# Row scores of a causal attention as four column tiles of 32 queries, in five units and three visits per step

## The chip, the cores and the metric

One core of one Trainium2 chip runs the whole program. The metric is the device time of one execution in microseconds (us); lower is better. Before the change it is 334.55 us, the median of 3 runs (334.45 to 335.13).

## What is computed

A transformer block on x of 2 x 512 x 512 (batch, tokens, width), in FP32, with attention and feed-forward side by side:

```python
xn = layernorm(x)
q = (xn @ wq.T + bq)            # 32 heads of 16
k, v = xn @ wk.T + bk, xn @ wv.T + bv     # one head of keys and values, shared
scores = where(causal, q @ k.T / sqrt(16), -inf)
attn = softmax(scores) @ v
hidden = silu(octonion_ternary(xn, w_gate)) * octonion_ternary(xn, w_up)   # 1366 wide, padded to 8 x 170
out = x + attn @ wo.T + bo + octonion_ternary(hidden, w_down)
```

`octonion_ternary` is a linear layer whose weights are rounded to -1, 0, 1 times a scale and expanded by a sign table into a full matrix.

## The kernel before, in words

The program is written engine by engine: each engine has one function with its instructions in their final order, and semaphores tie them together. No scheduler moves anything. The order on TensorE (PE) is the nest of loops at the end of its function, with small tables of numbers that say what is put in at which place.

Up to about 137 us the kernel loads, normalises, projects queries, keys and values, and runs the gate and up projections (`hidden` on PE, L851, in groups of 16 matmuls of 512 columns). After that comes the attention loop: the 64 (batch, head) pairs are handled as NG = 16 groups of GH = 4 heads, over 512 queries and 512 keys. Step k of the loop (k = 0 to 16) works on three groups at once:

- **column scores** of group k (`scores_by_column`, L931): ten blocks s = 0 to 9 of 128 keys x (4 heads x 128 queries), one matmul of 512 columns each. ScalarE (ACT) takes the exponential of each (L503) out of one of two PSUM banks, 4 and 5 in turn, so block s has to wait until the exponential of block s - 2 is done. The row maxima of the queries are already inside this product, as two extra rows of the stacked queries (98 rows instead of 96).
- **row scores** of group k + 2 (`scores_by_row`, L905 and L909): the same scores with queries on the partitions, made only so that VectorE (DVE) can take the maximum along each row (`maxima`, L685). Queries and keys are split into bfloat16 parts, so the product has 96 rows. L905 is a matmul with an identity that writes the causal mask onto the diagonal blocks; L909 adds the scores on top.
- **weighted sums** of group k - 1 (`weighted_sums`, L942) at s = 3: the stationary operand is `v` with 32 columns, so each of the four heads writes its own 32 partitions of one PSUM bank.

In between go the down projection (`down`, L882, two matmuls at a time at the places of DOWN_EVEN and DOWN_ODD) and, from step 12, the output projection (`project_out`, L959, FP32).

The row scores of a group come in six units (table UNITS, placed by UNIT_AT at s = 0, 2, 3, 5, 7, 9). A unit is a tile of 128 queries with 2 or 4 heads and all keys that the tile can see: (t + 1) x 128. Units alternate between two pairs of banks (0, 1 and 2, 3), and a unit waits for the maxima of the unit before the last (`rows_used`). Groups 0 and 1 are done early, one unit after each of the last twelve `hidden` groups (ROWS_AT), in banks 4 to 7.

When all maxima of a group are there, DVE splits them into two bfloat16 parts (`split_maxima`, L693, L695), PE transposes them (`turn_maxima`, L918, at s = 3 of a step), DVE copies the result (`copy_maxima`, L702), and SyncE (SP) stores it to DRAM and loads it again as two rows of the stacked queries (`load_maxima`, L250, L252). The column scores of the next step wait for that load. DVE also turns the weighted sums and their reciprocals (`turn_sums`, L708, L710; `turn_means`, L715) and adds the down projection to x (`add_down`, L667).

## Time and profile before

| what | us |
|---|---|
| median of 3 runs (334.45 to 335.13) | 334.55 |
| time of the profiled execution | 333.03 |
| its span in the profile | 331.3 |
| PE busy in the span | 318.6 |
| DVE busy | 223.7 |
| ACT busy | 162.7 |
| POOL (GpSimd) busy | 102.0 |
| row scores, scores proper (L909), 256 matmuls, busy | 56.2 |
| row scores, mask (L905), 176 matmuls, busy | 43.0 |
| row maxima (L685), 96 reductions, busy | 98.6 |

The span is the profiled execution from its first to its last instruction. Matmuls are pipelined: a record of PE shows the life of a matmul, and the records of neighbours overlap, so how fast PE works is read from the distance of their starts, not from their durations. PEld is the loading of the stationary operand, which runs beside PE. The names in the rows are the program's tensors: `ps` is PSUM, `raw` and `early` and `mgu` are buffers that are used again (the stacked queries lie in `raw`, the probabilities in `early` and `mgu`), `negm` holds the negated maxima.

### The profile page before, as it was taken

What the parts mean: (1) busy time and instruction counts of PE and PEld (TensorE: products, weight loads), DVE (VectorE), ACT (ScalarE), POOL (GpSimd) and SP (SyncE); (2) the same over time, 40 slices, a digit from 0 to 9 for tenths busy, and PEclk for the clock granted to TensorE, in tenths of its full rate; (3) what the DMA queues carried; (4) which work ended last, traced back from release to release, by engine and by line L of the source; (5) the groups of instructions that cost most, each with busy time, mean ns of one, the idle gap of its engine ahead of it and who ended that gap; (6) DMA issues with size and microseconds to landing.
All of it is one profiled execution on the core that took longest, in us unless ns stands there. A gap on an engine that the chain in (4) does not pass through costs nothing.

```text
span 331.3 us, 5087 instructions
## 1 busy us (share of the span) xinstructions
PE 318.6 (96%) x1909; PEld 153.8 (46%) x1909; DVE 223.7 (68%) x376; ACT 162.7 (49%) x284; POOL 102.0 (31%) x137
## 2 busy tenths in 40 slices
PE   6899999998999999899999999999999999999995
PEld 2544444444554445444545445545554454444441
DVE  4679984996455765776787687768876886851224
ACT  1526278757533333654555446544645464453420
POOL 4110003848444444432223213312332232222220
PEclk9999999999999999999999999999999999999999
DMA  8961000263100000010111011001101110000003
GB/s 251 383 220 35 32 32 33 81 184 117 35 0 3 0 0 4 0 32 22 50 49 32 23 50 50 26 28 50 49 15 39 49 36 17 34 3 33 35 33 127
DMA packets 16825, 18.94 MB, mean 57 GB/s; under 512 B 3969, under 2 KB 13185, under 8 KB 16801
## 3 DMA queue, kind: packets, MB, share of 16 engines
q1 hardware_dynamic: 15984, 18.06, 17.1%
q10 hardware_dynamic: 816, 0.56, 0.5%
q8 instruction: 15, 0.25, 0.3%
q14 instruction: 10, 0.07, 0.1%
HBM read 13.23 MB, written 5.37 MB: 56 GB/s over the span
## 4 chain that ended last, share of the span: by engine, by line
PE 77%; DVE 11%; issue 4%; ACT 2%; DMA 2%; SPq 2%; POOL 1%; POOLq 0%; DVEq 0%; ACTq 0%
PE ps L851 16%; PE ps L942 10%; PE ps L882 9%; PE ps L931 9%; PE ps L909 9%; PE ps L785 8%; PE ps L959 7%; DVE negm L685 6%; PE ps L905 4%; PE ps L791 2%; SPq L243 2%; DVE xnT L715 1%; DMA x_sb<-x 1%; PE ps L776 1%; PE ps L868 1%
## 5 line engine op out<-in xcount | busy, mean ns | idle before, releaser
L685 DVE TENSOR_REDUCE negm<-ps 128x4 f32<-128x1024 f32 (+2 forms) x96 | 98.6, 1037 | 21.3 <-PE ps L909 21.3
L851 PE MATMUL ps<-xhl,mgu 128*128 128x512 f16 (+1 forms) x352 | 78.9, 379 | 0.0
L503 ACT ACTIVATE mgu<-ps 128x512 f32<-128x512 f32 x80 | 47.3, 597 | 43.5 <-PE ps L931 42.0
L503 ACT ACTIVATE early<-ps 128x512 f32<-128x512 f32 x80 | 47.2, 596 | 41.4 <-PE ps L931 39.9
L931 PE MATMUL ps<-raw,kstack 98*128 98x512 bf16 x160 | 59.7, 380 | 0.1
L909 PE MATMUL ps<-kstack,raw 96*128 96x256 bf16 (+3 forms) x256 | 56.2, 299 | 0.0
L882 PE MATMUL ps<-mdT,hbuf 128*128 128x512 f16 (+1 forms) x176 | 52.4, 378 | 0.0
L851 PEld LDWEIGHTS ps<-xhl,mgu 128*128 128x128 f16 (+1 forms) x352 | 34.5, 99 | 38.5 <-issue 0.6
L905 PE MATMUL ps<-maskq,identb 128*128 128x128 bf16 (+2 forms) x176 | 43.0, 244 | 3.8 <-DVE negm L685 3.6
L344 POOL TENSOR_SCALAR_AFFINE_SELECT mgu<-mgu 128x512 f32<-128x512 f32 x32 | 20.3, 635 | 65.8 <-ACT mgu L503 65.6
L344 POOL TENSOR_SCALAR_AFFINE_SELECT early<-early 128x512 f32<-128x512 f32 x32 | 20.3, 634 | 63.5 <-ACT early L503 63.3
L324 POOL TENSOR_TENSOR hbuf<-hid,hbuf 128x512 f16<-128x512 f32 (+1 forms) x22 | 26.8, 1218 | 36.4 <-ACT hbuf L460 36.3
L646 DVE SCALAR_TENSOR_TENSOR gated<-ps,sig 128x512 f32<-128x512 f32 (+1 forms) x22 | 15.1, 689 | 26.8 <-ACT sig L453 26.8
L909 PEld LDWEIGHTS ps<-kstack,raw 96*128 96x128 bf16 x256 | 23.7, 98 | 18.2
L959 PE MATMUL ps<-wo_sb,xnT 128*128 128x512 f32 x64 | 31.4, 595 | 0.7 <-DVE xnT L715 0.7
L460 ACT ACTIVATE hbuf<-hid 128x512 f16<-128x512 f32 (+1 forms) x22 | 13.8, 628 | 29.4 <-DVE hid L652 29.4
L785 PE MATMUL ps<-xnT,early 128*128 128x512 f32 x64 | 28.2, 595 | 0.0
L905 PEld LDWEIGHTS ps<-maskq,identb 128*128 128x128 bf16 x176 | 16.9, 98 | 20.4 <-DVE negm L685 8.7
L931 PEld LDWEIGHTS ps<-raw,kstack 98*128 98x128 bf16 x160 | 15.4, 96 | 22.7 <-issue 7.9
L708 DVE STREAM_TRANSPOSE sig<-ps 128x512 f32<-128x512 f32 x16 | 11.5, 717 | 18.3 <-PE ps L942 18.3
L882 PEld LDWEIGHTS ps<-mdT,hbuf 128*128 128x128 f16 (+1 forms) x176 | 16.8, 98 | 11.1
L453 ACT ACTIVATE sig<-ps,gscale 128x512 f32<-128x512 f32 (+1 forms) x22 | 15.0, 681 | 9.2 <-PE ps L851 9.2
(92 smaller groups left out, 306.2 us busy)
## 6 DMA issues: line engine op xcount, KB each, us to landing
raw<-q_parts SPq DMA_DIRECT2D x96, 64.0 KB, 2.3
q_parts<-hbuf SPq DMA_DIRECT2D x8, 256.0 KB, 2.3
out<-x_sb SPq DMA_DIRECT2D x8, 256.0 KB, 2.0
early<-wqT SPq DMA_DIRECT2D x1, 1024.0 KB, 7.8
x_sb<-x SPq DMA_DIRECT2D x2, 512.0 KB, 11.9
wo_sb<-woT SPq DMA_DIRECT2D x1, 1024.0 KB, 15.7
q_parts<-hbuf SPq DMA_DIRECT2D x8, 128.0 KB, 1.7
raw<-wg SPq DMA_DIRECT2D x1, 680.0 KB, 9.6
```

Source lines behind the costliest of these rows:

```text
L324: nc.gpsimd.tensor_tensor(hbuf[0:rows, 1, m, cols], hid[0:rows, b, :], hbuf[0:rows, 0, m, cols], ALU.subtract).then_inc(hlo_ready, 1)
L344: nc.gpsimd.affine_select(out=corner, in_=corner, compare_op=ALU.is_ge, fill=0.0, base=0, pattern=[[0, GH], [1, P]], channel_multiplier=-1 ...
L503: nc.scalar.activation(dst, ps[:, 4 + s % 2, :].rearrange("p (h q) -> p h q", h=GH), ACT.Exp, scale=float(HD) ** -0.5).then_inc(exp_ready, 1)
L685: nc.vector.tensor_reduce(negm[:, g % 2, heads[0]:heads[-1] + 1, t], src, axis=AX.X, op=ALU.max, negate=True).then_inc(rows_used, 1)
L785: last = nc.tensor.matmul(ps[:, Q_BANK + m, :], wq_sb[:, c, m * P:(m + 1) * P], xnT[:, c, b * T:(b + 1) * T], start=c == 0, stop=c == DC - 1)
L851: last = nc.tensor.matmul(ps[0:rows, bank, :], w[:, c, m * P:m * P + rows], xh[:, c, t], start=c == 0 and h == 0, stop=c == DC - 1 and h == 1)
L882: last = nc.tensor.matmul(ps[:, DOWN_BANK, :], hbuf[0:rows, h, m, tile * P:(tile + 1) * P], mdT[0:rows, m, :], start=m == 0 and h == 0, st ...
L905: nc.tensor.matmul(diag, identb[:], maskq[:].unsqueeze(1).to_broadcast([P, per, P]), start=True, stop=False, skip_group_check=True)
L909: last = nc.tensor.matmul(ps[:, bank, a * keys:(a + 1) * keys], qstack[0:BANDS, at_q:at_q + P], kstack[0:BANDS, (g // GB) * T:(g // GB) * ...
L931: nc.tensor.matmul(ps[:, 4 + s % 2, :].rearrange("p (h q) -> p h q", h=GH), kstack[:, at_k:at_k + P], qs[:, :, t * P:(t + 1) * P], start=T ...
L942: last = nc.tensor.matmul(ps[h * VW:(h + 1) * VW, SUMS_BANK, kc * P:T], v_sb[:, g // GB * TT + kc, :], probs[g % 2][:, at:at + WIDTH[kc]], ...
L959: last = nc.tensor.matmul(ps[:, bank, :], attnT[:, c, t * P:(t + 1) * P], wo_sb[:, c, :], start=c == 0, stop=c == DC - 1, skip_group_check ...
```

## The change

The row scores are cut differently. A block is now a pair of query tiles of only 32 queries (QB = 32, 16 such tiles), and one tile of 32 queries of all four heads fills the 128 partitions of a PSUM bank: head h is a matmul with 32 stationary columns that writes partitions 32 h to 32 h + 31. The even tile of block a goes to one bank and the odd one to its neighbour; they see 32 (2a + 1) and 32 (2a + 2) keys. The mask is a matmul of 64 or 32 columns with a stationary `pick` of 32 columns (an identity of 32) instead of 128 or more columns with an identity of 128.

There are five units, (blocks 3 and 2), (4 and 1), (6 and 0), (7), (5), in banks 0-1, 0-1, 2-3, 0-1, 2-3. They are made in three visits per step, at s = 0 (the first), s = 3 (two) and s = 6 (two). Groups 0 and 1 are made in three visits each, after every second `hidden` group. FREE says for which unit's maxima each waits. The transposed maxima of groups 1 and later go to bank 4, one of the two of the column scores, so `turn_maxima` waits for the exponential of block 2, and column block 4 waits for the copy (`mt_read`). DVE takes a maximum per block (two reductions in a unit of two blocks), and copies the transposed maxima ahead of the second unit. `negm` has 16 columns as before; the stores and loads of the maxima have another layout in DRAM, with runs of 64 bytes in the store and 1,024 in the load instead of 256 and 4,096.

```diff
-UNITS = [(1, (0, 1, 2, 3), 2), (0, (0, 1, 2, 3), 4), (2, (0, 1), 1), (2, (2, 3), 1), (3, (0, 1), 1), (3, (2, 3), 1)]
+QB = 32
+NQ = T // QB
+UNITS = [(0, ((3, 0), (2, 8 * QB))), (0, ((4, 0), (1, 10 * QB))), (2, ((6, 0), (0, 14 * QB))), (0, ((7, 0),)), (2, ((5, 0),))]
 NU = len(UNITS)
-UNIT_AT = {0: 0, 2: 1, 3: 2, 5: 3, 7: 4, 9: 5}
+FREE = [-1, 1, 0, 2, 3]
+VISITS = [(0,), (1, 2), (3, 4)]
+TURN_BANKS = [7] + [4] * (NG - 1)
+VISIT_AT = {0: 0, 3: 1, 6: 2}
...
             def maxima(g, n):
...
+                first, blocks = UNITS[n]
+                bank = 4 * (g < EARLY) + first
+                for a, col in blocks:
+                    keys = 2 * QB * (a + 1)
+                    last = nc.vector.tensor_reduce(negm[:, g % 2, 2 * a:2 * a + 2], ps[:, bank:bank + 2, col:col + keys],
+                                                   axis=AX.X, op=ALU.max, negate=True)
+                last.then_inc(rows_used, 1)
...
             def scores_by_row(g, n):
...
-                if g or n >= 2:
-                    pe.wait_ge(rows_used, NU * g + n - 1)
-                if g >= 1 and n == 3:
-                    pe.wait_ge(mt_read, g)
...
+                if NU * g + FREE[n] > 0:
+                    pe.wait_ge(rows_used, NU * g + FREE[n])
+                if g == 1 and n == 2:
+                    pe.wait_ge(mt_read, 1)
+                first, blocks = UNITS[n]
+                bank = 4 * (g < EARLY) + first
+                for a, col in blocks:
+                    end = col + 2 * QB * (a + 1)
+                    for odd in range(2):
+                        for h in range(GH):
+                            nc.tensor.matmul(ps[h * QB:(h + 1) * QB, bank + odd, end - (2 - odd) * QB:end], pick[:],
+                                             maskq[:, 0:(2 - odd) * QB], start=col == 0, stop=False, skip_group_check=True)
+                for a, col in blocks:
+                    for odd in range(2):
+                        keys = QB * (2 * a + odd + 1)
+                        for h in range(GH):
+                            at_q = (g % SLOTS) * GW + h * T + keys - QB
+                            last = nc.tensor.matmul(ps[h * QB:(h + 1) * QB, bank + odd, col:col + keys], qstack[0:BANDS, at_q:at_q + QB],
+                                                    kstack[0:BANDS, (g // GB) * T:(g // GB) * T + keys],
+                                                    start=False, stop=True, skip_group_check=True)
                 last.then_inc(rows_ready, 1)
...
             def turn_maxima(g):
                 pe.wait_ge(mparts_ready, g + 1)
-                if g == NG - 1:
-                    pe.wait_ge(rows_used, NU * NG)
+                if g:
+                    pe.wait_ge(exp_ready, NBLK * (g - 1) + MAXIMA_AT)
...
             def scores_by_column(g, s):
...
+                if s == MAXIMA_AT + 1 and g + 1 < NG:
+                    pe.wait_ge(mt_read, g + 2)
```

**How the instructions stand.** On PE at s = 3 of a step in the middle of the loop, before (L931 column scores, L905 mask, L909 row scores, L918 the turned maxima, L942 weighted sums):

```order
L931 MATMUL ps<-raw,kstack 128x512 [waits exp_ready]
L905 MATMUL ps<-maskq,identb 128x128 [waits rows_used]
L909 MATMUL ps<-kstack,raw 128x384
L905 MATMUL ps<-maskq,identb 128x128
L909 MATMUL ps<-kstack,raw 128x384
L918 MATMUL ps<-identb,mparts 32x128 [waits mparts_ready]
L942 MATMUL ps<-mgu,v_sb 32x512 [waits turned_ready,sel_ready,exp_ready]
```

and now, at the same block (L956 column scores, L923 mask, L930 row scores):

```order
L956 MATMUL ps<-raw,kstack 128x512 [waits exp_ready]
L923 MATMUL ps<-maskq,pick 32x64 [waits rows_used]
L923 MATMUL ps<-maskq,pick 32x64 x3
L923 MATMUL ps<-maskq,pick 32x32 x4
L923 MATMUL ps<-maskq,pick 32x64 x4
L923 MATMUL ps<-maskq,pick 32x32 x4
L930 MATMUL ps<-kstack,raw 32x288 x4
L930 MATMUL ps<-kstack,raw 32x320 x4
L930 MATMUL ps<-kstack,raw 32x96 x4
L930 MATMUL ps<-kstack,raw 32x128 x4
L923 MATMUL ps<-maskq,pick 32x64 [waits rows_used]
```

Two matmuls of each kind have become sixteen for the first unit of the visit, in fours that write the four quarters of the partitions; a second unit of the same size follows before the maxima are turned.

On PE at the end of step 4 and the start of step 5, before (L882 is the down projection):

```order
L882 MATMUL ps<-mdT,hbuf 128x512 x2
L931 MATMUL ps<-raw,kstack 128x512 [waits exp_ready] x2
L905 MATMUL ps<-maskq,identb 128x128 [waits rows_used]
L909 MATMUL ps<-kstack,raw 128x512
L905 MATMUL ps<-maskq,identb 128x128
L909 MATMUL ps<-kstack,raw 128x512
L931 MATMUL ps<-raw,kstack 128x512 [waits exp_ready,mrow_ld1]
L905 MATMUL ps<-maskq,identb 128x2x128 [waits rows_used,stack_ld1]
L909 MATMUL ps<-kstack,raw 128x256 x2
```

and now (L899 is the down projection):

```order
L899 MATMUL ps<-mdT,hbuf 128x512 x2
L956 MATMUL ps<-raw,kstack 128x512 [waits exp_ready]
L899 MATMUL ps<-mdT,hbuf 128x512 x2
L956 MATMUL ps<-raw,kstack 128x512 [waits exp_ready] x2
L956 MATMUL ps<-raw,kstack 128x512 [waits exp_ready,mrow_ld1]
L923 MATMUL ps<-maskq,pick 32x64 [waits rows_used,stack_ld1]
L923 MATMUL ps<-maskq,pick 32x64 x3
L923 MATMUL ps<-maskq,pick 32x32 x4
L923 MATMUL ps<-maskq,pick 32x64 x4
L923 MATMUL ps<-maskq,pick 32x32 x4
L930 MATMUL ps<-kstack,raw 32x224 x4
```

The last unit has moved away from between column block 9 and block 0 of the next step; three column blocks stand in a row.

On DVE in one step, before (L685 maxima, L702 copy, L708 and L710 the turned sums, L667 the down projection added):

```order
L685 TENSOR_REDUCE negm<-ps 128x4 [waits rows_ready] x2
L702 COPY mrows<-ps 32x128 [waits mrow_st1,mt_ready]
L685 TENSOR_REDUCE negm<-ps 128x2 [waits rows_ready]
L708 STREAM_TRANSPOSE sig<-ps 128x512 [waits mean_ready,pv_ready]
L710 RECIPROCAL rden<-sig 128x16 [waits turned_ready]
L685 TENSOR_REDUCE negm<-ps 128x2 [waits rows_ready] x2
L667 SCALAR_TENSOR_TENSOR x_sb<-ps,fscale,x_sb 128x512 [waits down_ready]
L685 TENSOR_REDUCE negm<-ps 128x2 [waits rows_ready]
```

and now (L692 maxima, L710 copy, L716 and L718 the turned sums):

```order
L692 TENSOR_REDUCE negm<-ps 128x2 [waits rows_ready]
L692 TENSOR_REDUCE negm<-ps 128x2
L710 COPY mrows<-ps 32x128 [waits mrow_st1,mt_ready]
L692 TENSOR_REDUCE negm<-ps 128x2 [waits rows_ready]
L692 TENSOR_REDUCE negm<-ps 128x2
L692 TENSOR_REDUCE negm<-ps 128x2 [waits rows_ready]
L692 TENSOR_REDUCE negm<-ps 128x2
L716 STREAM_TRANSPOSE sig<-ps 128x512 [waits mean_ready,pv_ready]
L718 RECIPROCAL rden<-sig 128x16 [waits turned_ready]
L692 TENSOR_REDUCE negm<-ps 128x2 [waits rows_ready] x2
```

Six reductions have become eight, and the copy stands behind the first unit.

## Rows read from the trace of the kernel before

**Rows 1.** The page, parts 1 and 2: busy time and granted clock

```profile
PE 318.6 (96%) x1909; PEld 153.8 (46%) x1909; DVE 223.7 (68%) x376; ACT 162.7 (49%) x284; POOL 102.0 (31%) x137
...
PEclk9999999999999999999999999999999999999999
```

**Rows 2.** Windows over three steps: each engine's busy time, TensorE clock, DMA share, GB/s

```profile
161.81:173.24 11.43, 11.35 (x90) 5.59 (x86) 8.46 (x12) 5.99 (x11) 3.13 (x5) 1.00 0.13 36
173.24:184.07 10.83, 10.83 (x88) 5.40 (x84) 8.53 (x12) 5.97 (x10) 3.12 (x5) 1.00 0.15 40
184.07:195.54 11.47, 11.07 (x89) 5.43 (x84) 8.70 (x13) 5.86 (x10) 3.13 (x5) 1.00 0.14 37
```

**Rows 3.** The chain that ended last, three pieces: start, us, what

```profile
13.26 6.87 PE ps L785 x16
...
93.64 3.46 PE ps L851 x16
...
150.90 2.15 PE ps L942 x32
```

**Rows 4.** Timeline of PE at 186.8: start, us, instruction (the starts give the pace)

```profile
187.04 0.22 PE L905 MATMUL ps<-maskq,identb 128*128 128x128 bf16 x1
187.10 0.33 PE L909 MATMUL ps<-kstack,raw 96*128 96x384 bf16 x1
187.26 0.22 PE L905 MATMUL ps<-maskq,identb 128*128 128x128 bf16 x1
```

**Rows 5.** Timeline of PEld inside one set of weighted sums

```profile
184.31 0.14 PEld L942 LDWEIGHTS ps<-mgu,v_sb 128*32 128x32 f32 x4 [0.29 <-issue]
```

**Rows 6.** Line L798, the narrowest matmuls: durations, first and last start

```profile
57.35 0.66 PE L798 MATMUL ps<-identf,early 16*128 16x16 f32 x8
```

**Rows 7.** Timeline of PE around 194 to 195.4

```profile
193.99 0.38 PE L931 MATMUL ps<-raw,kstack 98*128 98x512 bf16 x1
194.76 0.23 PE L905 MATMUL ps<-maskq,identb 128*128 128x128 bf16 x1 [0.39 <-DVE negm L685]
...
195.06 0.33 PE L909 MATMUL ps<-kstack,raw 96*128 96x384 bf16 x1
195.31 0.23 PE L918 MATMUL ps<-identb,mparts 128*32 128x128 bf16 x1
```

**Rows 8.** Timeline of PE over one set of weighted sums

```profile
183.85 2.37 PE L942 MATMUL ps<-mgu,v_sb 128*32 128x512 f32 x32
186.16 0.39 PE L931 MATMUL ps<-raw,kstack 98*128 98x512 bf16 x1
```

**Rows 9.** Waits over the three steps: us in total, times, longest

```profile
PEld ps L905 <- DVE negm L685: 1.9, 3, 0.9
```

**Rows 10.** Timeline of PE at 189.8 to 190.9

```profile
189.78 0.59 PE L931 MATMUL ps<-raw,kstack 98*128 98x512 bf16 x2
...
190.93 0.38 PE L931 MATMUL ps<-raw,kstack 98*128 98x512 bf16 x1
```

**Rows 11.** Timeline of ACT at the same place

```profile
190.19 1.08 ACT L503 ACTIVATE early<-ps 128x512 f32<-128x512 f32 x2 [0.61 <-PE ps L931]
```

**Rows 12.** Groups of L685 over the three steps: busy us, mean ns | idle before

```profile
L685 DVE TENSOR_REDUCE negm<-ps 128x2 f32<-128x1024 f32 x6 | 7.3, 1224 | 3.1 <-PE ps L909 3.1
...
L685 DVE TENSOR_REDUCE negm<-ps 128x4 f32<-128x512 f32 x3 | 2.0, 675 | 0.0
```

**Rows 13.** Timeline of PE as the attention loop starts

```profile
139.54 0.38 PE L931 MATMUL ps<-raw,kstack 98*128 98x512 bf16 x1
141.44 0.23 PE L905 MATMUL ps<-maskq,identb 128*128 128x128 bf16 x1 [1.52 <-DVE negm L685]
...
142.15 0.39 PE L931 MATMUL ps<-raw,kstack 98*128 98x512 bf16 x1
```

**Rows 14.** DMA of the maxima: issues, KB each, median us to landing

```profile
minus_maxima<-mrows SPq DMA_DIRECT2D x16, 8.0 KB, 1.3
```

**Rows 15.** Timeline of SP in the step at 184: the load of the maxima

```profile
185.71 0.24 SPq L252 DMA_DIRECT2D raw<-minus_maxima  x1
```

More of the change, by code:

```diff
@@ L52 @@
 MDT_AT = {6: (0, 3), 7: (3, 6), 8: (6, 9), 9: (9, MF)}
-ROWS_AT = {10 + NU * g + n: (g, n) for g in range(EARLY) for n in range(NU)}
-MAXIMA_EARLY = {18: 0}
+ROWS_AT = {10 + 2 * (len(VISITS) * g + v): (g, v) for g in range(EARLY) for v in range(len(VISITS))}
+MAXIMA_EARLY = {17: 0}
 BY_ACT = (2, 3)
@@ L62 @@
 DOWN_STEPS = 3 * NT // 2
-DOWN_ADDED = {3 * j + a: (2 * j + b - 1, n) for j in range(NT // 2) for a, b, n in ((1, 1, 4), (3, 2, 2))}
+DOWN_ADDED = {3 * j + a: (2 * j + b - 1, n) for j in range(NT // 2) for a, b, n in ((1, 1, 2), (3, 2, 0))}
 MAXIMA_AT = 3
@@ L731, in _ @@
                     if B * m + b in ROWS_AT:
-                        g, n = ROWS_AT[B * m + b]
-                        maxima(g, n)
-                        if n == NU - 1:
+                        g, v = ROWS_AT[B * m + b]
+                        for n in VISITS[v]:
+                            maxima(g, n)
+                        if v == len(VISITS) - 1:
                             split_maxima(g)
@@ L743, in _ @@
             for k in range(NG + 1):
-                for n in range(NU):
-                    if k + EARLY < NG:
-                        maxima(k + EARLY, n)
-                    if n == 1 and k + 1 < NG:
-                        copy_maxima(k + 1)
-                    if k in DOWN_ADDED and DOWN_ADDED[k][1] == n:
-                        add_down(DOWN_ADDED[k][0])
-                    if n == 2 and k > DOWN_STEPS:
-                        add_output(k - DOWN_STEPS - 1)
-                    if n == 2 and k:
-                        turn_sums(k - 1)
-                if k + EARLY < NG:
+                rows, down_added = k + EARLY < NG, DOWN_ADDED.get(k)
+                if rows:
+                    maxima(k + EARLY, 0)
+                if down_added and down_added[1] == 0:
+                    add_down(down_added[0])
+                if k > DOWN_STEPS:
+                    add_output(k - DOWN_STEPS - 1)
+                if k + 1 < NG:
+                    copy_maxima(k + 1)
+                if rows:
+                    maxima(k + EARLY, 1)
+                    maxima(k + EARLY, 2)
+                if k:
+                    turn_sums(k - 1)
+                if rows:
+                    maxima(k + EARLY, 3)
+                    maxima(k + EARLY, 4)
+                if down_added and down_added[1]:
+                    add_down(down_added[0])
+                if rows:
                     split_maxima(k + EARLY)
@@ L895, in scores_by_row @@
                     pe.wait_ge(stack_ld[g % 2], 16 * len(PAIRS) * (g // 2 + 1))
-                if g or n >= 2:
-                    pe.wait_ge(rows_used, NU * g + n - 1)
-                if g >= 1 and n == 3:
-                    pe.wait_ge(mt_read, g)
-                t, heads, per = UNITS[n]
-                keys = (t + 1) * P
-                for at in range(len(heads) // per):
-                    bank = 4 * (g < EARLY) + 2 * (n % 2) + at
-                    diag = ps[:, bank, 0:per * keys].rearrange("p (h k) -> p h k", h=per)[:, :, keys - P:keys]
-                    nc.tensor.matmul(diag, identb[:], maskq[:].unsqueeze(1).to_broadcast([P, per, P]),
-                                     start=True, stop=False, skip_group_check=True)
-                    for a in range(per):
-                        at_q = (g % SLOTS) * GW + heads[at * per + a] * T + t * P
-                        last = nc.tensor.matmul(ps[:, bank, a * keys:(a + 1) * keys], qstack[0:BANDS, at_q:at_q + P],
-                                                kstack[0:BANDS, (g // GB) * T:(g // GB) * T + keys],
-                                                start=False, stop=a == per - 1, skip_group_check=True)
```

63 lines of the change are left out of this document (31 added, 32 removed).

## Prediction

> **What bounds the kernel now.** I read the profile's page first. PE is busy 318.6 of 331.3 us, and its granted clock is full, 2.4 GHz, in every slice [rows 1]. But records of PE overlap, so busy does not mean full. The windows over three steps of the attention loop come next: 33.73 us for three, 11.24 a step, with PE busy in nearly all of it, DVE in 8.5 and ACT in 5.9 [rows 2]. The three steps stand for the twelve or so of their kind. The pace comes from starts: 16 matmuls of 512 columns take 3.46 us, 0.216 each or 0.422 ns per column [rows 3]; two neighbours of 128 and 384 columns start 0.06 and 0.16 apart, the same per column [rows 4]. The work of three steps at that pace is 30 column blocks (6.5), 44 down matmuls (9.5), the row scores (3 x 3.03, below) and the weighted sums (3 x 2.15) [rows 3], 31.5 of 33.73. So PE streams over 93% of the time, and what it does not stream is a little each of three things: waits of the row scores for DVE, waits of the column scores for ACT, and gaps where PE goes over to matmuls with 32 stationary columns and back. The change touches all of these. A column that leaves PE is time won; DVE is waited for in places, not on average.
>
> **Step 1, columns.** A group of 4 heads streams 4 x 1,280 = 5,120 columns of scores and 2,048 of mask, 7,168 in 27 matmuls: 3.03 us. Now it has 32 sets of four matmuls, one per head, that write different partitions. The widths of the 16 score sets are 32, 64, ... 512, together 4,352; the masks are 8 sets of 64 and 8 of 32, together 768. If the four of a set run abreast this is 5,120 columns, 2.16 us; one after another it is 20,480, 8.65 us. The weighted sums tell which. They are 16 matmuls of the same form, four heads x 1,280 columns in FP32. An FP32 matmul of 512 columns is recorded as two, each of 6.87/16 = 0.43 us [rows 3], so one after another they would take 4 x 2.5 x 0.86 = 8.6 us. The row says 2.15 [rows 3]. They run abreast, exactly fourfold, so I take 2.16.
>
> **Step 2, narrow sets.** The narrowest set with 32 stationary columns in the trace is far wider than 32 columns (0.0135 us) or 64 (0.027). Lower bound: streaming alone, nothing added. Upper bound: the narrowest matmuls in the trace, eight of 16 columns; their starts span 0.66 - 0.21 us of the last one, 0.064 apart [rows 6]; were every one of 128 to cost that, a group would take 8.2 us. Nearest is the loading inside the weighted sums: four loads of 0.11 us each fit into 0.14 [rows 5], so four pairs of load and matmul are issued within about 0.03. I take 0.03 for each set of 64 columns or less. There are 18, nine of each width: 9 x 0.0165 + 9 x 0.003 = 0.18. With a few ns per set for the rest (0.07), a group takes 2.4 us and **saves 0.63**.
>
> **Step 3, changes of form.** In the trace L909 with 384 columns (0.16 us) starts at 195.06 and L918 with 32 stationary columns at 195.31 [rows 7]: 0.09 us are lost on the way in. On the way out, 2.31 us lie between the start of the sums and the next column block [rows 8]; 2.15 is streaming and 0.03 the issue of a set, so about 0.13 is lost. A step has one way in and out now, at s = 3. With three visits it has three, since the second visit joins the sums: four more crossings, 4 x 0.11 = **+0.45** a step. The Trainium skill (TensorEngine Tiling, Key Properties) says that a change of tiling mode, unlike a change of tile, drains the engine; the trace agrees, with the 0.09 here.
>
> **Step 4, waits for DVE.** In three steps the mask matmuls wait three times for maxima, 1.9 us of PEld in all [rows 9]. Part of that lies beside the streaming of the column block before: at 194.76 the matmul starts 0.77 after the block, of which 0.22 is streaming, so 0.55 of the 0.9 is lost [rows 7, 9]. Scaled, 0.3 a step. Now a unit's bank is asked for again three blocks later or more: unit 1 waits for unit 0 of the visit before, unit 3 for unit 1, unit 4 for unit 2, and the first of the next step for unit 3. Between visits 1 and 2 lie the sums and three blocks (over 4 us), and DVE needs 1.2 + 1.4 for units 1 and 2. DVE's sum hardly moves: two outputs of 512 elements each take 1.224 us, four of 128 0.675 [rows 12], which is 1.07 ns per element and 0.13 fixed. 4,608 elements in 8 reductions give 6.0 us against 6.2. I take the waits as gone: **-0.3**. If that cover is gone they come back, rival C.
>
> **Step 5, waits for ACT.** Block s needs the exponential of s - 2. From the rows: block at 189.78, exponential from 190.19, 0.60 long, and the block that needs it at 190.93 [rows 10, 11]: 1.15 from start to start. Here stood two blocks, one unit and no down matmul, and 0.18 was lost. Now the unit at s = 9 is gone, and also those at 2, 5 and 7. Between blocks 7 and 9 lie two blocks (0.43) and one down pair (0.43), so 0.29 is lost in each step; at the end of every third step blocks 8, 9 and 0 stand alone, 0.43 more. The other places are filled by downs, visits or sums. 3 x 0.29 + 0.43 - 0.18 over three steps: **+0.37**.
>
> Steps 1 to 5 give -0.63 + 0.45 - 0.30 + 0.37 = -0.11 for steps 1 to 11, -1.2 us. In steps 12 and 13 output projections stand between the blocks, and step 5 falls away: 2 x -0.48 = -1.0. Step 14 has no visit, so the turn of the maxima now waits for exponential 2: +0.4.
>
> **Start of the loop.** In step 0 PE stands still from 139.54 + 0.22 to 141.44 since DVE is behind with the last early unit [rows 13]. The early groups now end one `hidden` group sooner, and unit 1 needs unit 0 alone: -1.7. Against it, column block 4 has no sums before it in this step and waits for the copied maxima (about +0.5), and exponentials pace blocks 2 and 3 (+0.2): **-1.0**.
>
> **Early groups.** Two groups save 2 x 0.63; six visits add 12 crossings, 1.3: 0. **The maxima's DMA.** The store lands after 1.3 us [rows 14] and will have 64-byte runs. The load goes out at 185.95 and is needed at 190.93 [rows 10, 15], so even twice the time stays hidden: 0. The queue of SP is in the same order. One more constant on POOL at the start is ready well before anything uses it: 0.
>
> Sum: -1.2 - 1.0 + 0.4 - 1.0 = -2.8 us, 333.0 to 330.2 in the profiled execution. The median of the runs is 1.5 above that execution, so I forecast 334.55 - 2.8 = **331.8 us**.
>
> **Rivals.** *A, narrow sets cost more (slower).* The sum rests on 0.03 us per narrow set. There are 18 x 16 = 288 of them, so 0.01 more each eats the whole gain, and 0.06 gives +8.6, 340.4 us. For it: 128 loads of 32 columns per group instead of 27, each close behind the other, a thing that no row shows. Against it: the issue inside the sums. Chance 0.20. *B, narrow matmuls are not abreast at all.* Each is issued alone, at the pace of rows 6: 8.2 - 2.4 more per group, +93, about 425 us. The fourfold sums speak against it. Chance 0.04. The Trainium skill (TensorEngine Tiling, Instruction Overhead) says that a matmul of one column takes as long as one of some 60, and advises against tiling where the free dimension is small; an estimate from that page, 25 ns for each of four, is 0.1 per narrow set and +20 us. *C, DVE's waits move instead of going (slower).* Visits hand over two units at once, and on DVE the copy of the maxima now stands ahead of unit 1: DVE stands still until PE has turned them, and units 1 to 4, the turned sums, add_down and the split queue behind it. If PE finds one unit of each step unread, as now, 0.3 stays: 13 x 0.3 = +3.9, 335.7 us. It decides once DVE starts unit 1 over 2 us after the visit. Chance 0.16. *D, ACT is not waited for* (the 1.15 shrinks because blocks come sooner one after another): -4 more, 327.8 us. Chance 0.10. *My forecast:* 0.50.
>
> **Numbers.** A measurement tells 0.2%, 0.67 us, from no change. Faster: D, and 0.85 of the forecast's 0.50, 0.52. Same: 0.12, from the forecast's edge and a small A or C. Slower: 0.36. The range reaches from D to the 0.06 of A, 327.5 to 340.5; B, the dearer half of A and anything below D are left out.
>
> **What would show it.** Right: the three visits take 0.5, 1.1 and 0.9 us on PE and the steps about 11.1; rows of PEld before the column blocks show waits for ACT at block 9; none for DVE before the masks; PE starts column block 4 of the first step about a microsecond sooner. Wrong: visits of over 3 us together (A), starts of the narrow matmuls 0.06 apart (B), masks waiting for L692 (C), no wait at block 9 (D).

## The result and the profile after

The changed kernel takes **328.84 us**, the median of 4 runs (328.63 to 329.05), where the kernel before took 334.50 in 4 runs beside it (333.10 to 335.13). The ratio is 0.9836, with a 95% interval of 0.9805 to 0.9868. That is faster by 5.7 us, where 2.8 was forecast. The two profiled executions stand 4.3 apart (333.03 and 328.77), their spans 331.3 and 327.0.

The page of the changed kernel, its part on busy times, then the clock over the span, then groups:

```profile
PE 315.8 (97%) x3525; PEld 144.8 (44%) x3525; DVE 211.4 (65%) x408; ACT 161.1 (49%) x284; POOL 102.0 (31%) x139
...
PEclk9999999999999999999999999999999999999999
...
L692 DVE TENSOR_REDUCE negm<-ps 128x2 f32<-128x512 f32 (+7 forms) x128 | 89.0, 744 | 19.5 <-PE ps L930 19.5
```

Against [rows 1], PE has 1,616 matmuls more and 2.8 us less of busy time. DVE has 32 reductions more and 12 us less. Neither difference is the gain, since PE's records overlap and DVE is not full. Where the time went is read from the windows between the starts of the weighted sums, the same three steps as in [rows 2]:

```profile
161.00:172.02 11.02, 10.98 (x192) 5.04 (x187) 8.46 (x15) 5.86 (x10) 3.13 (x5) 1.00 0.13 33
172.02:182.60 10.58, 10.54 (x189) 4.82 (x185) 7.08 (x13) 5.86 (x10) 3.13 (x5) 1.00 0.18 48
182.60:193.69 11.09, 10.70 (x189) 4.90 (x185) 8.01 (x15) 5.87 (x10) 3.12 (x5) 1.00 0.14 37
```

Three steps take 32.69 us instead of 33.73: 0.35 less for each in this stretch. The chain of waits gives the whole loop, since each step has one set of weighted sums on it (start, us, what):

```profile
149.91 2.15 PE ps L967 x32
...
270.08 2.15 PE ps L967 x32
...
291.51 2.27 PE ps L967 x32
```

Before, these sets started at 150.90 [rows 3], 273.96 and 295.80. So the first is 0.99 earlier. But 0.31 of this does not come from the change: the long run of `hidden` groups begins that much earlier in this execution, and no row scores stand ahead of it. The chain of the kernel before, then that of the changed one:

```profile
77.38 3.45 PE ps L851 x16
```

```profile
77.07 3.45 PE ps L868 x16
```

In after_half_max, whose program is the same as the changed kernel's up to there, this piece stands at 77.60, so it moves from one execution to the next. The change's own part of the 0.99 is 0.68.

The eleven steps from the first set to the twelfth take 120.17 instead of 123.06, which is 2.89 less (0.26 a step). The next two take 21.43 instead of 21.84 (0.41 less). From the set at 291.51 to the end of the span nothing differs, 35.5 us in both. Together 4.3 us, the distance of the two profiled executions, 4.0 of them behind the start of the `hidden` groups. The other 1.4 us of the 5.7 are in none of these segments; the section on before_third finds them.

The timeline of PE shows the three visits (s = 6, s = 0 and s = 3, in the order of time):

```profile
175.42 0.38 PE L956 MATMUL ps<-raw,kstack 98*128 98x512 bf16 x1
175.73 0.23 PE L923 MATMUL ps<-maskq,pick 128*32 128x64 bf16 x8
175.79 0.59 PE L930 MATMUL ps<-kstack,raw 96*32 96x480 bf16 x8
176.21 0.22 PE L923 MATMUL ps<-maskq,pick 128*32 128x64 bf16 x8
176.27 0.48 PE L930 MATMUL ps<-kstack,raw 96*32 96x352 bf16 x8
176.68 0.60 PE L899 MATMUL ps<-mdT,hbuf 128*128 128x512 f16 x2
...
178.86 0.38 PE L956 MATMUL ps<-raw,kstack 98*128 98x512 bf16 x1
179.17 0.28 PE L923 MATMUL ps<-maskq,pick 128*32 128x64 bf16 x16
179.29 0.53 PE L930 MATMUL ps<-kstack,raw 96*32 96x224 bf16 x16
179.75 0.39 PE L956 MATMUL ps<-raw,kstack 98*128 98x512 bf16 x1
...
181.37 0.28 PE L923 MATMUL ps<-maskq,pick 128*32 128x64 bf16 x16
...
182.38 0.22 PE L941 MATMUL ps<-identb,mparts 128*32 128x128 bf16 x1
...
188.36 0.81 PE L956 MATMUL ps<-raw,kstack 98*128 98x512 bf16 x2
189.52 0.38 PE L956 MATMUL ps<-raw,kstack 98*128 98x512 bf16 x1 [0.35 <-ACT early L514]
```

Four sets of masks (16 matmuls) go out between 179.17 and 179.29: **0.03 us a set**, as taken in step 2. The last column block before a visit has 0.31 to the next start instead of 0.216, so the way in costs 0.10. Unit 0 lies between 179.17 and 179.75, with 0.47 of work and 0.11 for the way out. The visits at s = 3 and s = 6 hold 1.01 (181.37 to 182.38) and 0.85 (175.73 to 176.68, less the 0.10). Together 2.33 us, where 2.4 was forecast. The last two rows show the new waits for ACT. Blocks 8 and 9 are two records within 0.81, so block 9 starts 0.43 after block 8, 0.21 more than the pace. Block 0 of the next step starts 0.73 after block 9, 0.51 more.

### The profile page after: what moved, and what is told of

It reads as the page before. It is cut to its first block, busy times and chain, and to the rows that moved or that the text cites. A ratio compares the mean times of both kernels' runs of the same rounds, so it can differ in the third digit from the quotient of the medians.

```text
span 327.0 us, 8370 instructions
## 1 busy us (share of the span) xinstructions
PE 315.8 (97%) x3525; PEld 144.8 (44%) x3525; DVE 211.4 (65%) x408; ACT 161.1 (49%) x284; POOL 102.0 (31%) x139
## 4 chain that ended last, share of the span: by engine, by line
PE 83%; ACT 4%; issue 4%; DVE 3%; DMA 2%; SPq 2%; POOL 1%; POOLq 0%; DVEq 0%; ACTq 0%
PE ps L868 17%; PE ps L899 12%; PE ps L956 11%; PE ps L967 10%; PE ps L930 9%; PE ps L802 8%; PE ps L984 7%; PE ps L923 4%; PE ps L808 2%; SPq L250 2%; DMA x_sb<-x 1%; PE ps L793 1%; ACT early L514 1%; PE ps L885 1%; DMA q_parts<-hbuf 1%
## 5 line engine op out<-in xcount | busy, mean ns | idle before, releaser
L692 DVE TENSOR_REDUCE negm<-ps 128x2 f32<-128x512 f32 (+7 forms) x128 | 89.0, 744 | 19.5 <-PE ps L930 19.5
L514 ACT ACTIVATE early<-ps 128x512 f32<-128x512 f32 x80 | 46.5, 596 | 41.7 <-PE ps L956 39.9
L514 ACT ACTIVATE mgu<-ps 128x512 f32<-128x512 f32 x80 | 46.5, 596 | 40.6 <-PE ps L956 38.8
L956 PE MATMUL ps<-raw,kstack 98*128 98x512 bf16 x160 | 58.5, 382 | 2.9 <-ACT mgu L514 1.0
L899 PE MATMUL ps<-mdT,hbuf 128*128 128x512 f16 (+1 forms) x176 | 52.6, 380 | 0.0
L930 PE MATMUL ps<-kstack,raw 96*32 96x224 bf16 (+15 forms) x1024 | 40.7, 277 | 0.0
L956 PEld LDWEIGHTS ps<-raw,kstack 98*128 98x128 bf16 x160 | 15.4, 96 | 35.4 <-issue 12.9
L923 PEld LDWEIGHTS ps<-maskq,pick 128*32 128x32 bf16 x1024 | 14.3, 95 | 22.7 <-issue 15.7
L899 PEld LDWEIGHTS ps<-mdT,hbuf 128*128 128x128 f16 (+1 forms) x176 | 15.7, 98 | 18.2 <-issue 3.7
L930 PEld LDWEIGHTS ps<-kstack,raw 96*32 96x32 bf16 x1024 | 20.3, 94 | 3.3
L923 PE MATMUL ps<-maskq,pick 128*32 128x64 bf16 (+1 forms) x1024 | 20.6, 187 | 0.6 <-DVE hid L663 0.6
L967 PE MATMUL ps<-early,v_sb 128*32 128x512 f32 (+3 forms) x256 | 18.9, 433 | 0.0
```

Of the source, the lines that this page charges most:

```text
L514: nc.scalar.activation(dst, ps[:, 4 + s % 2, :].rearrange("p (h q) -> p h q", h=GH), ACT.Exp, scale=float(HD) ** -0.5).then_inc(exp_ready, 1)
L692: last = nc.vector.tensor_reduce(negm[:, g % 2, 2 * a:2 * a + 2], ps[:, bank:bank + 2, col:col + keys], axis=AX.X, op=ALU.max, negate=True)
L899: last = nc.tensor.matmul(ps[:, DOWN_BANK, :], hbuf[0:rows, h, m, tile * P:(tile + 1) * P], mdT[0:rows, m, :], start=m == 0 and h == 0, st ...
L923: nc.tensor.matmul(ps[h * QB:(h + 1) * QB, bank + odd, end - (2 - odd) * QB:end], pick[:], maskq[:, 0:(2 - odd) * QB], start=col == 0, sto ...
L930: last = nc.tensor.matmul(ps[h * QB:(h + 1) * QB, bank + odd, col:col + keys], qstack[0:BANDS, at_q:at_q + QB], kstack[0:BANDS, (g // GB) ...
L956: nc.tensor.matmul(ps[:, 4 + s % 2, :].rearrange("p (h q) -> p h q", h=GH), kstack[:, at_k:at_k + P], qs[:, :, t * P:(t + 1) * P], start=T ...
```

## The experiments

The kernel before ran beside the experiments each time: 334.35 us with the first four, 334.52 with the next four, 334.52 with the last four. Ratios are against it. "Steps" below are the eleven between the first and the twelfth set of weighted sums, read from the chain as above.

### before_again: the kernel before, unchanged

The question was whether the 1.5 us between the first profile and the median are waits that vary from one execution to the next (Theory W).

> The kernel before, unchanged, profiled again. Theory W (waits for DVE vary): its runs spread over 1 us or more, and where this profiled execution differs from the first in time, the difference lies in the idle time of the masks behind the maxima (L905 behind L685), 3.4 us of matmul starts in the loop in the first trace. Rival R (the extra gain is columns and the forecast's error is in the pace of the narrow matmuls): the two traces agree in those waits within 0.3 us, and the spread comes from the start or the end of the program.

Measured: 333.04 us (332.85 to 335.04, 12 runs), ratio 0.9994 (0.9973 to 1.0015). Its profile, of 333.06 us, has every step and every wait as in the first. What varies is the clock: seven of the twelve runs took 332.85 to 333.06 us at a mean granted clock of 1.00, five took 334.57 to 335.04 at 0.995, and none lies between. The idea of varying waits falls. So does the other half of Rival R, that the spread comes from the start or the end of the program: before_third, below, shows it in the middle.

### before_half_max: DVE's waits taken out of the kernel before

```diff
-                    src = ps[:, banks, 0:per * keys].rearrange("p b (h k) -> p (b h) k", h=per)
+                    src = ps[:, banks, 0:per * keys].rearrange("p b (h k) -> p (b h) k", h=per)[:, :, 0:keys // 2]
...
-                    src = ps[:, banks, 0:keys]
+                    src = ps[:, banks, 0:keys // 2]
```

The maxima leave out the second half of each block's keys; PE, ACT and the order stay. DVE becomes faster by 41 us over the kernel.

> The kernel before, with each maximum taken over the first half of the keys only: PE does the same, DVE's reductions fall from 6.2 to some 3.5 us a step. The output can differ in rounding, since the maxima are only a stabiliser. Theory W: the waits of the masks for DVE vanish, 0.28 us a step and the 1.7 us stall at the start of the loop: about 5 us less than before in the same chip's runs, 329 us, and the spread shrinks to some 0.4 us. Rival R: DVE was waited for only beside other limits, and the kernel gains under 2 us, since the exponentials and the crossings take the place.

Measured: **328.4 us** (328.38 to 328.43, 5 runs), ratio 0.983 (0.9807 to 0.9852); 329 was expected if the waits vanish. The steps take 120.55 us: 2.51 less than before, 0.23 each. The two steps behind them gain 0.85 together, and the start of the loop 1.2. PE's timeline there, where the kernel before stands still until 141.44 [rows 13]:

```profile
139.54 0.38 PE L931 MATMUL ps<-raw,kstack 98*128 98x512 bf16 x1
140.32 0.23 PE L905 MATMUL ps<-maskq,identb 128*128 128x128 bf16 x1 [0.40 <-DVE negm L685]
```

What follows: waits for DVE cost the kernel before 0.23 us a step, 0.85 in the two steps behind the eleven and 1.2 at the loop's start. Their loss alone is worth as much as the whole change. That the fourfold matmuls, the crossings and the waits for ACT nearly cancel one another is a subtraction; no run has one of them alone.

### after_half_max: the same in the changed kernel

```diff
-                    last = nc.vector.tensor_reduce(negm[:, g % 2, 2 * a:2 * a + 2], ps[:, bank:bank + 2, col:col + keys],
+                    last = nc.vector.tensor_reduce(negm[:, g % 2, 2 * a:2 * a + 2], ps[:, bank:bank + 2, col:col + keys // 2],
```

It too leaves the second half of the keys out of the maxima.

> The changed kernel with the same halved reductions. Theory W: no mask waits for DVE in it any more, so nothing is gained but at the start of the loop: 0 to 0.4 us. Rival C of the prediction (the waits have moved): 1 us or more is gained.

Measured: 329.02 us (328.61 to 329.20, 5 runs), ratio 0.9845 (0.9822 to 0.9869). The steps take 120.17 us, exactly as in the changed kernel. A DVE with 37 us less to do gains nothing, so no wait for it is left on the path of the steps: rival C is not in this kernel.

### no_masks: the mask matmuls dropped

```diff
-                            nc.tensor.matmul(ps[h * QB:(h + 1) * QB, bank + odd, end - (2 - odd) * QB:end], pick[:],
-                                             maskq[:, 0:(2 - odd) * QB], start=col == 0, stop=False, skip_group_check=True)
...
-                        keys = QB * (2 * a + odd + 1)
+                        keys = 2 * QB * (a + 1)
...
-                                                    start=False, stop=True, skip_group_check=True)
+                                                    start=col == 0, stop=True, skip_group_check=True)
```

This leaves the causal mask out of the row maxima alone (the even tile is widened, so that every column read is written). A maximum that only keeps the exponentials in range may be taken over more keys: softmax is the same with any subtracted constant.

> The changed kernel without the mask matmuls: the even tile of a block sees as many keys as the odd one, and the maxima run over all keys of the block, also up to 63 later ones. Left out: the causal mask in the maxima, which only stabilise the exponentials. 16 of 32 sets of a group go (768 columns), 8 get 32 columns more. If a narrow set costs 0.03 us, as in the trace, 16 x 0.030 - 8 x 0.0135 = 0.37 us a group and 5.9 us in 16 groups, 323 us; if PE's gain is then given back in waits for exponentials, 3 us or less. If the masks were hidden or cheaper than they look, under 2 us.

Measured: 323.84 us (323.34 to 323.96, 5 runs), ratio 0.9693 (0.9667 to 0.9718), 5.0 us below the changed kernel, where 5.9 was expected. The steps take 116.41 us, 0.34 less each. With a set of narrow matmuls at 0.03 it would be 0.37: the sets dropped are 16 in a group, 0.48, and eight sets are wider by 32 columns (8 x 0.0135 = 0.11). The 0.34 measured makes a set 0.028. The rest of the miss lies outside the steps and was not followed up.

### third_visit_at_7: the third visit one block later

```diff
-VISIT_AT = {0: 0, 3: 1, 6: 2}
+VISIT_AT = {0: 0, 3: 1, 7: 2}
```

The new wait for ACT at block 9 would be filled by work that PE has anyhow.

> The changed kernel with the third visit at column block 7 instead of 6, nothing else. Theory E (the columns' gain is given back in waits for exponentials): block 9 no longer waits (0.20 in each of 12 steps of the trace), while the three bare blocks at the end of every third step wait longer (0.73 in one place before, about 0.72 now): 2.0 to 2.4 us less than the changed kernel, about 326.6. Rival (the wait at block 9 is covered by later slack, or DVE's maxima of the later visit are then late): no change or slower.

Measured: 331.63 us (331.22 to 331.87, 6 runs), ratio 0.9928 (0.9906 to 0.9951): **slower** than the changed kernel by 2.8. The steps take 122.52 us, 0.21 more each. PE's waits over the whole kernel (us in total, times, longest) name what came in place of ACT:

```profile
PEld ps L923 <- DVE negm L692: 10.3, 15, 1.4
...
PE ps L923 <- DVE negm L692: 3.3, 8, 0.9
```

And PE's timeline and DVE's at one such place:

```profile
170.49 0.38 PE L956 MATMUL ps<-raw,kstack 98*128 98x512 bf16 x1
171.31 0.28 PE L923 MATMUL ps<-maskq,pick 128*32 128x64 bf16 x16 [0.44 <-DVE negm L692]
```

```profile
166.29 2.09 DVE L692 TENSOR_REDUCE negm<-ps 128x2 f32<-128x1024 f32 x2 [1.64 <-PE ps L930]
168.41 0.53 DVE L701 CAST mparts<-negm 128x16 bf16<-128x16 f32 x1
168.98 0.61 DVE L703 TENSOR_TENSOR mparts<-negm,mparts 128x16 bf16<-128x16 f32 x1
169.51 0.70 DVE L723 STREAM_TRANSPOSE xnT<-gated 128x512 f32<-128x512 f32 x1
170.14 1.11 DVE L692 TENSOR_REDUCE negm<-ps 128x2 f32<-128x512 f32 x2
```

DVE idles 1.64 us for the third visit, then has both its units, the splitting and a transpose in a row before the next step's unit 0, whose bank the visit at s = 3 wants. DVE is busy 8.4 of 11.2 us here and still late: the order binds, not the sum. This is rival C, which one block of delay brings about.

### five_visits: each unit by itself

```diff
-VISIT_AT = {0: 0, 3: 1, 6: 2}
+VISIT_AT = {0: (0,), 2: (1,), 3: (2,), 5: (3,), 7: (4,)}
...
-                        for n in VISITS[VISIT_AT[s]]:
+                        for n in VISIT_AT[s]:
```

Two visits more are four crossings more in each step.

> The changed kernel with its five units at five places of the loop's steps, at blocks 0, 2, 3, 5 and 7, the early groups as they are. Two more places that are not beside the weighted sums: 4 more crossings of 0.10 a step, 14 steps, +5.7 us; the wait at block 9 goes, -2.3. Theory X (each crossing costs PE 0.10 us in full): +3 to +3.8 us against the changed kernel, 332 to 332.6. Rival (crossings are hidden in the waits for exponentials): within 1 us of it.

Measured: 334.75 us (334.50 to 337.62, 10 runs), ratio 1.0046 (1.0015 to 1.0078). It is 5.9 above the changed kernel, where 3 to 3.8 was expected with the wait at block 9 gone. The steps take 124.55 us, 0.40 more each, as much as four crossings at 0.10. That is consistent with the price read from the timeline, but no clean measure of it, since the waits moved as well. Three of the ten runs took 337.4 to 337.6 at a mean clock of 0.988, the others about 334.6 at 1.00.

### old_units_three_visits: the old shapes in three visits

```diff
-UNIT_AT = {0: 0, 2: 1, 3: 2, 5: 3, 7: 4, 9: 5}
+UNIT_AT = {0: (0, 1), 4: (2, 3), 7: (4, 5)}
...
-                        scores_by_row(k + EARLY, UNIT_AT[s])
+                        for n in UNIT_AT[s]:
+                            scores_by_row(k + EARLY, n)
```

This was to show what the grouping does without the new form.

> The kernel before with its own six units, two at a time at blocks 0, 4 and 7, nothing else. It tells what the placement does alone. If the waits for DVE came from a unit at nearly every block (one bank pair asked for soon after), they do not go by grouping two units, since each unit still waits for the one before the last, now the same place of the visit before: I expect them to fall from 0.3 to about 0.1 a step, and the waits for exponentials to rise by 0.1 to 0.2: 333 to 335 us. If the whole gain of the change lay in the visits, about 329.

Measured: 340.41 us (340.17 to 340.46, 4 runs), ratio 1.0198 (1.0160 to 1.0237); 333 to 335 was expected. The steps take 128.09 us, 0.46 more than before each, and one row of PE's waits is three quarters of the 5.0 us more:

```profile
PE ps L882 <- DVE x_sb L667: 3.8, 3, 1.3
```

Grouped units hold DVE for so long that `add_down` comes late, and the down projection, which needs its bank, stalls PE by 1.3 us in every third step. It isn't the clean test it was meant as. It shows only that the old units gain nothing by this grouping. Which of the rest, the shapes, the sizes or the banks, makes the grouping pay in the changed kernel, no run separates.

### masks_best: three small moves at once

The third visit at 7, the last down pair from 7 to 8, and the last turn of the maxima into bank 3, so that it need not wait for an exponential:

```diff
-TURN_BANKS = [7] + [4] * (NG - 1)
-VISIT_AT = {0: 0, 3: 1, 6: 2}
+TURN_BANKS = [7] + [4] * (NG - 2) + [3]
+VISIT_AT = {0: 0, 3: 1, 7: 2}
...
-             {1: (5, 6), 2: (6, 7), 4: (7, 8), 5: (8, 9), 6: (9, 10), 7: (10, MF)}]
+             {1: (5, 6), 2: (6, 7), 4: (7, 8), 5: (8, 9), 6: (9, 10), 8: (10, MF)}]
...
-                if g:
+                if 0 < g < NG - 1:
...
-                if s == MAXIMA_AT + 1 and g + 1 < NG:
+                if s == MAXIMA_AT + 1 and g + 2 < NG:
```

> The changed kernel with three moves against waits for exponentials: third visit at block 7; in steps k mod 3 = 1 the last down pair at block 8 instead of 7; the last group's maxima turned in bank 3, so that step 14 waits neither for exponential 2 (0.73) nor for the copy. From the trace: 12 x 0.20 + 4 x 0.43 + 0.7 = 4.8 us less, 324.0 us, if nothing else takes their place; 326.5 if only the visit's move counts.

Measured: 330.30 us (330.26 to 330.46, 4 runs), ratio 0.9896 (0.9865 to 0.9927), far from the 324.0 that was expected, and from the 326.5. The visit at 7 has DVE's waits with it, as in third_visit_at_7, which the expectation had left out. The turn in bank 3 does its part: steps 12 and 13 together take 20.67 us, against 21.28 in third_visit_at_7.

### visit_7_half_max: the third visit at 7, with a faster DVE

The edits of third_visit_at_7 and after_half_max together; it leaves the second half of the keys out of the maxima.

> The kernel with the third visit at block 7, with each maximum over the first half of the keys only. With the visit at 7 the masks waited for DVE again (3.3 us of PE in 8 places) and 2.8 us were lost. Theory D (DVE's chain of the third visit's maxima, the split and the first unit of the next step was full at block 6 already): with shorter reductions the waits vanish and the move pays as foreseen, 2.0 to 2.8 us below the changed kernel, 326 to 327 us. Rival (the loss lies in PE or ACT themselves): 330 us or more.

Measured: **327.05 us** (326.77 to 327.16, 4 runs), ratio 0.9788 (0.9753 to 0.9822). The steps take 118.75 us: 3.77 less than with the whole maxima at the same place, and 1.42 less than in the changed kernel. So at s = 7 the waits for DVE cost 0.34 a step, and without them the move is worth 0.13 a step, part of the wait for ACT at block 9. The time is 1.8 below the changed kernel, a little short of the 2.0 to 2.8 of Theory D and far from its rival's 330, so both halves of the explanation of third_visit_at_7 hold.

### before_third and before_fourth: looking for the 1.5 us

Both are the kernel before, unchanged, to profile an execution at a mean clock of 0.995.

> The kernel before, once more. Its executions fall into two groups: 333.0 us with a mean granted clock of 1.00 and 334.6 us with 0.995, about half each; those of the changed kernel are all at 1.00. Theory H (clock): in the dearer group PE is granted 1.2 instead of 2.4 GHz once, for some 3 us, and 0.005 x 333 = 1.7 us are lost there; I expect the place right behind the 1.7 us in which PE waits for DVE at the start of the attention loop (us 139.8 to 141.4), as in the run with five places, whose profile shows the clock at 0.50 from 142 to 146 us. Rival: the slower clock lies at the start of the program or at its end, where no kernel differs. If this execution is of the group at 1.00, it tells nothing of it.

> As the run before it: another chance to see an execution of the group with clock 0.995.

Measured: 334.42 us at a mean clock of 0.994 and 334.55 at 0.995. The windows of before_third at the start of the loop, 1 or 2 us each (the number behind POOL's is TensorE's clock):

```profile
138.00:140.00 2.00, 1.69 (x12) 0.70 (x10) 1.93 (x3) 1.94 (x5) 1.67 (x2) 1.00 0.00 0
140.00:141.00 1.00, 0.00 (x0) 0.00 (x0) 1.00 (x2) 0.41 (x1) 0.08 (x1) 1.00 0.00 0
141.00:142.00 1.00, 0.70 (x4) 0.38 (x4) 0.84 (x2) 0.00 (x0) 0.00 (x0) 0.63 0.00 0
142.00:143.00 1.00, 1.00 (x5) 0.35 (x4) 0.41 (x2) 0.00 (x0) 0.00 (x0) 0.50 0.00 0
143.00:144.00 1.00, 1.00 (x4) 0.34 (x3) 0.67 (x1) 0.60 (x1) 0.21 (x1) 0.50 0.05 8
144.00:145.00 1.00, 1.00 (x6) 0.56 (x5) 0.00 (x0) 0.59 (x1) 0.42 (x1) 0.66 0.00 0
145.00:146.00 1.00, 1.00 (x7) 0.44 (x5) 0.94 (x1) 0.30 (x2) 0.00 (x0) 1.00 0.04 8
```

And two rows of its timeline of PE:

```profile
141.30 0.29 PE L905 MATMUL ps<-maskq,identb 128*128 128x128 bf16 x1 [1.52 <-DVE negm L685]
...
142.88 1.06 PE L882 MATMUL ps<-mdT,hbuf 128*128 128x512 f16 x2
```

The first execution that I profiled has this instead, one window of 4 us:

```profile
142.00:146.00 4.00, 4.00 (x24) 2.00 (x24) 2.51 (x4) 2.64 (x5) 1.00 (x2) 1.00 0.02 4
```

The wait of 1.52 us is in both. In before_third the clock is at half, 1.2 GHz, right behind it, until about 144.7, and the two down matmuls take 1.06 us where they take 0.60 at full clock. In the first execution the clock stays at 2.4 GHz. The lost clock adds up to 0.37 + 0.50 + 0.50 + 0.34 = 1.71 us. From the column block ahead of the wait to the first set of weighted sums it is 12.89 us (139.40 to 152.29) instead of 11.36 (139.54 to 150.90), 1.53 more; the eleven steps behind it take 123.07, as ever. The profile of before_fourth loses 1.71 in the same place.

The Trainium skill (TensorE: Matmul & The Clock Gate, HAM oscillation) tells of a kernel whose TensorE waits for DMA between bursts of work, is throttled, and starts the next burst at half rate. The waits there are longer than this one. The rows of before_third show the same order of things, with 0.50 behind the wait of 1.52 us; the same wait in the first execution did not do it, so here it happens in part of the executions only.

Of all 57 recorded executions of the kernel before, 23 took 332.85 to 333.28 us and 34 took 334.35 to 335.13; none lies between.

### no_masks_turned_early: the best version

The edit of no_masks, and of masks_best all but the visit at 7.

> The changed kernel without masks in the maxima, as in the run without masks, and with two of the three moves: last down pair of steps k mod 3 = 1 at block 8, and the last group's maxima turned in bank 3 so that step 14 does not wait for exponential 2. Visits at 0, 3 and 6. From the traces: step 14 0.7 us less (13.83 against 14.57 between the two runs with the visit at 7), the bare blocks 0.3 us in four places: 2 us less than without masks alone, 321.9 us. Rival (DVE's add of the down projection then holds back the next step): no gain but step 14's.

Measured: **322.42 us** (321.99 to 322.58, 4 runs), ratio 0.9646 (0.9617 to 0.9675). It beats both kernels, by 12.1 and 6.4 us, and no_masks by 1.4, where 2 was expected. The steps take 0.60 less than in no_masks, and the two behind them 0.62. Like no_masks it leaves the causal mask out of the maxima only. The timeline of PE at the turn of the last group:

```profile
284.67 0.59 PE L950 MATMUL ps<-raw,kstack 98*128 98x512 bf16 x2
285.20 0.23 PE L935 MATMUL ps<-identb,mparts 128*32 128x128 bf16 x1
```

In the changed kernel this row is at 291.29 and carries a wait of 0.56 us for ACT.

```profile
291.29 0.22 PE L941 MATMUL ps<-identb,mparts 128*32 128x128 bf16 x1 [0.56 <-ACT early L514]
```

## Why the prediction was right in direction and half the size

The forecast was 2.8 us, the result is 5.7. Its two parts are 1.45 too small in the profiled executions and 1.4 in what I laid on top of them.

**What bounds the kernel** held. PE streams, and the gain is made of small pieces. In steps 1 to 11 they are those of steps 1 to 5. At the start and behind the twelfth set the totals are near the forecast, but the parts are not.

**Steps 1 and 2, columns and narrow sets** were right in mechanism, and 0.03 us for a set of four is what the rows after show. A and B fall with it. The Trainium skill (TensorEngine Tiling, Instruction Overhead) gives each matmul some 60 cycles and advises against tiling a dimension that is small already; an estimate from it was 0.1 per narrow set, and the trace does not agree, with 0.03 for four loads and four matmuls. Mis-sized by little: the new visits cost 2.33 us, not 2.4, and the old units cost more than their 7,168 columns at the pace of 512. The unit of 1,024 columns that begins at 187.04 [rows 4] ends 0.45 later, 0.44 ns per column. From start to start the six units take 0.66, 0.44, twice 0.45 and twice 0.55, 3.10 for a group, not 3.03. Steps 1 and 2 save 0.77, not 0.63.

**Step 3, crossings** was right: 0.10 in, 0.11 out, and 0.15 out of the FP32 sums, +0.43 a step for +0.45.

**Step 4, waits for DVE** was right: before_half_max puts them at 0.23 a step, where I took 0.3, and after_half_max shows that none is left. The reductions of a group take 5.6 us (89.0 for 16), where I took 6.0. C is absent by one block only. Its mechanism is real, as third_visit_at_7 shows with +0.21 a step.

**Step 5, waits for ACT** was right in place: 0.21 at block 9 for 0.29, and 0.51 for 0.43 at block 0 of every third step. Net +0.32 instead of +0.37. D falls.

**The sum for steps 1 to 11** is the step that failed in the profiled executions, and the term in it is the saving of steps 1 and 2. With the measured values the sum is -0.77 + 0.43 - 0.23 + 0.32 = -0.25, and the chain shows -0.26. The forecast was -0.11. The terms are of 0.2 to 0.8 us, so an error of 0.1 or 0.2 in the first doubles their sum, and over eleven steps the sum is 1.7 us short. Two choices are behind it: the old side was priced by the pace of wide matmuls, though a row with the narrower ones was at hand, and the new side was rounded up.

**Steps 12 to 14.** -0.41 for -0.6 behind the twelfth set, and that it is near is luck. The first of the two stretches takes 10.99 us instead of 12.06, 1.07 less where I had 0.48: the kernel before waited 0.74 for DVE there, more than in any of the eleven steps. The second takes 10.44 instead of 9.78, 0.66 more where I had 0.1 less: the turn of the maxima waits 0.56 for ACT, and block 0 waits for ACT too, which step 5 had as fallen away. The kernel before, then the changed one:

```profile
285.25 0.23 PE L905 MATMUL ps<-maskq,identb 128*128 128x128 bf16 x1 [0.74 <-DVE negm L685]
```

```profile
289.05 0.39 PE L956 MATMUL ps<-raw,kstack 98*128 98x512 bf16 x1 [0.34 <-ACT mgu L514]
```

**The start.** -0.99 for -1.0 is luck as well. 0.31 of it was there before the change could act, and 0.27 is the early groups, which I had at nothing (first column block 59.90 us behind the start of the `hidden` groups before, 59.63 now). From the first column block to the first set of weighted sums it is 13.21 instead of 13.62, 0.41 less where I had 1.0. The stall for DVE is gone as forecast, and the waits for the copy (0.41 for 0.5) and for ACT (0.17 for 0.2) are there. But the first visit now waits 0.62 for DVE to be done with the last `hidden` group, where 0.22 was lost before; the forecast does not have this:

```profile
137.70 0.28 PE L923 MATMUL ps<-maskq,pick 128*32 128x64 bf16 x16 [0.62 <-DVE hid L663]
...
141.34 0.38 PE L956 MATMUL ps<-raw,kstack 98*128 98x512 bf16 x1 [0.41 <-DVE mrows L710]
```

The maxima's DMA stayed at 1.4 us and hidden.

**The median.** The second step that failed is the sentence "The median of the runs is 1.5 above that execution, so I forecast 334.55 - 2.8". I carried the 1.5 over as a constant. It is none: it is the half clock behind the stall at the start of the loop, in part of the executions. The profiled execution was one without it, so its clock row [rows 1] could not show it. Of the change's four runs none has it, with clocks of 0.999 and 1.00, and neither have the five of before_half_max, where the stall is gone too. So the change takes away the stall at the start of the loop, and with it the 1.4 us of the median. Of the size of this part some is chance: the median of the kernel before falls on the dearer side in the four runs of the result, and on the other in before_again (333.04), against which the change is worth 4.2. With both steps mended and the rest as it stood, the forecast would have been 2.9 + 1.0 - 0.4 + 1.0 + 1.5 = 6.0, near the 5.7, with the luck of the two terms above in it.

What stays open: why the same wait halves the clock in one execution and not in the next. And five_visits has a half clock from 140 to 147 in its profiled execution, and the same mean clock, 0.988, in two more of its ten runs, without any wait as long as 1.5 us; there the waits are of 0.62, 0.17 and 0.47, one soon after another, so a short wait is no safeguard by itself. The changed kernel has the first two of them and the half clock in no run. What is shown is that the changed kernel and before_half_max, in which the wait of 1.52 us is gone, have mean clocks of 0.998 or more in all their runs.

## What to carry to other kernels

Narrow column tiles, four abreast, pay even at 32 and 64 columns, but each visit to that form costs 0.2 us of crossings, so gather them and weigh the order of the engine that reads them: DVE was late at 75% busy. Where a gain is a small sum of larger terms, price both sides from rows of their own width. Before a median's distance to a profiled execution is carried over as a constant, compare the mean granted clock of the runs: a stall of an otherwise busy PE may cost itself once in waiting and nearly once more in clock behind it.

## What the hardware showed that I had not expected

- The clock: 1.7 us of standing still on PE (139.62 to 141.30 in before_third) is followed in part of the executions by a stretch at 1.2 GHz (0.63, 0.50, 0.50, 0.66 of the full clock in the four windows of before_third from 141 to 145 us), worth 1.5 us. The full-clock runs of before_again lie within 0.21 us of each other.
- Four matmuls of 32 stationary columns with their four loads are issued in 0.03 us, also where they stream 64 columns only. The loads are hidden completely: the eight matmuls from 175.79 on, of 480 and 512 columns, four abreast and each with a load, hand over after 0.42 us (176.21), the pace of 992 columns at 0.422 ns.
- Changing between 128 and 32 stationary columns costs 0.10 us in, 0.11 out, and 0.15 out of FP32 sums.
